# A routed expert stage with eight experts to a group, gate weights in gathered rows, and dense result blocks

### What is the reference?

```python
logits = x @ gate_w.T                              # 1024 x 32
# three of eight groups of logits are kept, the others are set to 0
probs = softmax(masked logits)
topk_w, topk_idx = top_k(probs, 6);  topk_w *= 16
pos = rank of this (token, expert) among all pairs of the expert
slot = expert * 48 + pos if pos < 48 else dropped
xb = buf[:E * C].reshape(32, 48, 256)              # the tokens of each expert
g, u = split(einsum('ech,ehf->ecf', xb, w_gate_up))   # 256 -> 2 x 176
yb = einsum('eci,eih->ech', silu(g) * u, w_down)      # 176 -> 256
out = einsum('tk,tkh->th', topk_w, y_pairs)        # weighted sum of a token's 6 rows
out = out + silu(gs) * us @ ws_down                # shared expert
```

### What was edited?

The expert stage is rebuilt. Slots in the one-hot are dense, 48 to an expert, in four groups of eight experts; the one-hot of a group is made, indexed and turned group by group, the last two inside the loop over pairs. A gathered row is now 288 wide: 256 values and the token's 32 gate weights, so that a slot's weight is picked from the row by a mask of two columns on GpSimd; the weight parts in the index matmul are gone. Seven weight pairs fit in SBUF. The result rows of a pair are written to a ring of four tiles (largest part by ScalarE, remainder by VectorE, two smaller parts by GpSimd) and copied by DMA into 12 dense blocks; the sum over blocks has 12 x 3 matmuls a sequence in place of 16 x 3. The shared expert's products move from GpSimd and ScalarE to VectorE. Two memsets of ones are made as 32-bit words.

```diff
-KT0 = E0 * SLOTC // P
+NPR = E0 // 2
+NBLK = E0 * CAP // P
+RW0 = L + E0
+YW = 3 * L
...
+AHEAD = 7
...
-        OH = R1[:, :].bitcast(BF16).rearrange("p (b e c) -> p b e c", b=B, e=E0)
-        OHT = r2(0, 8192).bitcast(BF16).rearrange("p (k t) -> p k t", k=KT0)
-        Y = r2(8192, 6144).bitcast(BF16).rearrange("p (k s n) -> p k s n", k=KT0, s=3)
-        XG = r2(14336, 1024, "p (s n) -> p s n", s=4)
-        XB = r2(15360, 512, "p (s k n) -> p s k n", s=2, k=LB)
-        base = [0]
+        WGX = R1[:, 0:4 * 1408].rearrange("p (s k f) -> p s k f", s=8, k=LB)
+        WDX = R1[:, 5632:5632 + 2048].rearrange("p (s k n) -> p s k n", s=4, k=2)
+        WDN = XN[:, :, :].rearrange("p b l -> p (b l)").rearrange("p (s k n) -> p s k n", s=4, k=2)
+        def w_up(k):
+            i = k % AHEAD
+            return WG[:, 2 * i:2 * i + 2] if i < NPAIR else WGX[:, 2 * (i - 3):2 * (i - 3) + 2]
+        def w_down(k):
+            i = k % AHEAD
+            if i < NPAIR:
+                return WD[0:HI, 2 * i:2 * i + 2]
+            return WDX[0:HI, 2 * (i - 3):2 * (i - 3) + 2] if i < 5 else WDN[0:HI, 2 * (i - 5):2 * (i - 5) + 2]
+        OH = r2(OHG // 2, 2 * OHG).bitcast(BF16).rearrange("p (g n) -> p g n", g=4)
+        OHTS = [r2(OHG // 2 * g, 1536).bitcast(BF16).rearrange("p (k t) -> p k t", k=3) for g in range(4)]
+        YBASE = 5 * OHG // 2
+        Y = r2(YBASE, NBLK * YW // 2).bitcast(BF16).rearrange("p (k n) -> p k n", k=NBLK)
+        YT = r2(YBASE + 4608, 4 * YW // 2).bitcast(BF16).rearrange("p (s n) -> p s n", s=4)
+        XG = r2(YBASE + 6144, 4 * RW0, "p (s n) -> p s n", s=4)
+        XB = r2(YBASE + 7296, 512, "p (s k n) -> p s k n", s=2, k=LB)
...
+        def ypieces(k):
+            for e in (2 * k, 2 * k + 1):
+                lo = CAP * e
+                while lo < CAP * e + CAP:
+                    hi = min(CAP * e + CAP, lo // P * P + P)
+                    yield SLOTC * (e % 2) + lo - CAP * e, hi - lo, lo // P, lo % P
+                    lo = hi
...
+            sp.wait_ge(job_act, 8)
+            for k in range(NPAIR, AHEAD):
+                load_up(k)
+                if k < 5:
+                    load_down(k)
             sp.wait_ge(ln_ok, LN3)
-            sp.dma_start(rows_d.ap()[1:T + 1, :].rearrange("(b s) l -> s b l", b=B), XN[:, :, :])\
-              .then_inc(rows_out, 16)
-            for k in range(NPAIR, KT0 + 1):
-                if k < KT0:
-                    sp.wait_ge(gu_pe, k - NPAIR + 1)
-                    load_up(k)
-                if k > NPAIR:
-                    sp.wait_ge(y_pe, k - NPAIR)
-                    load_down(k - 1)
-            sp.wait_ge(y_pe, KT0)
+            sp.dma_start(rows_d.ap()[1:T + 1, 0:L].rearrange("(b s) l -> s b l", b=B), XN[:, :, :]).then_inc(rows_out, 16)
+            sp.wait_ge(rows_out, 16)
+            sp.wait_ge(xt_pe, QC)
+            load_down(5)
+            load_down(6)
+            sp.wait_ge(pw_ok, 1)
+            sp.dma_start(rows_d.ap()[1:T + 1, L:RW0].rearrange("(b s) e -> s b e", b=B), EX).then_inc(pw_out, 16)
+            def compact(k):
+                sp.wait_ge(y_ok, k + 1)
+                for row, n, blk, at in ypieces(k):
+                    sp.dma_start(Y[at:at + n, blk, :], YT[row:row + n, k % 4, :]).then_inc(yc_out[blk], 16)
+            for k in range(NPR):
+                if k + AHEAD < NPR:
+                    sp.wait_ge(gu_pe, k + 1)
+                    load_up(k + AHEAD)
+                if k >= 1 and k - 1 + AHEAD < NPR:
+                    sp.wait_ge(y_pe, k)
+                    load_down(k - 1 + AHEAD)
+                if k >= 1:
+                    compact(k - 1)
+            compact(NPR - 1)
...
-            pool.wait_ge(kp_out, 16 * QC)
-            def shared(u):
-                n2, f = divmod(u, 3)
-                m = SHF[f][1]
-                pool.wait_ge(sh_th, u + 1)
-                done(pool.tensor_tensor(SGT[0:m, u % 2, :], SGT[0:m, u % 2, :], THS[0:m, u % 2, :], ALU.mult))
-                pool.tensor_tensor(SA[0:m, f, n2 * 512:n2 * 512 + 512], SGT[0:m, u % 2, :], SUP[0:m, u % 2, :],
-                                   ALU.mult).then_inc(sh_act, 1)
-                pool.wait_ge(sh_act, u + 1)
-            shared(0)
-            shared(1)
-            pool.wait_ge(vl_ok, 1)
-            done(pool.tensor_tensor(EX, EX, VL.rearrange("p (b e) -> p b e", b=B), ALU.mult))
-            w = EX.rearrange("p b (k e) -> p (b k) e", e=2)
-            part = [RH[:, :, :, 2 + 2 * s:4 + 2 * s].rearrange("p b k e -> p (b k) e") for s in range(3)]
-            done(pool.tensor_copy(part[0], w))
-            done(pool.tensor_tensor(w, w, part[0], ALU.subtract))
-            done(pool.tensor_copy(part[1], w))
-            pool.tensor_tensor(part[2], w, part[1], ALU.subtract).then_inc(rh_ok, 1)
-            pool.wait_ge(rh_ok, 1)
-            shared(2)
-            shared(3)
-            shared(4)
-            pool.wait_ge(ix_ok, 1)
+            pool.wait_ge(ot_pe, 4)
+            pool.memset(OH[:, :, B * 8 * CAP:OHG], 0.0).then_inc(const_ok, 1)
             pool.wait_ge(rows_out, 16)
             pool.wait_ge(zrow_out, 16)
-            for k in range(KT0):
+            pool.wait_ge(pw_out, 16)
+            pool.wait_ge(hm_ok, 4)
+            def gather(k):
+                pool.wait_ge(ix_ok, k // 4 + 1)
                 if k >= 4:
                     pool.wait_ge(xb_pe, k - 3)
+                    pool.wait_ge(ws_ok, k - 3)
                 pool.indirect_dma_start(XG[:, k % 4, :], None, rows_d.ap(),
                                         bass.IndirectOffsetOnAxis(ap=IX[:, k:k + 1], axis=0))\
                     .then_inc(xg_in[k % 4], 16)
-                if k == 3:
-                    shared(5)
-            pool.wait_ge(oht_pe, KT0)
-            pool.wait_ge(ix_pe, 1)
+            def wscopy(k):
+                pool.wait_ge(xg_in[k % 4], 16 * (k // 4 + 1))
+                pool.tensor_tensor(WH[:, :], XG[:, k % 4, L + 2 * k:L + 2 * k + 2], HM[:, :], ALU.mult).then_inc(wh_ok, 1)
+                pool.wait_ge(wh_ok, k + 1)
+                pool.tensor_tensor(WS[:, k:k + 1], WH[:, 0:1], WH[:, 1:2], ALU.add).then_inc(ws_ok, 1)
+            def ysmall(k):
+                yt = YT[:, k % 4, :]
+                pool.wait_ge(yr_ok, k + 1)
+                pool.tensor_copy(yt[:, L:2 * L], YR[:, k % 2, :]).then_inc(ym_ok, 1)
+                pool.wait_ge(ym_ok, k + 1)
+                pool.tensor_tensor(yt[:, 2 * L:3 * L], YR[:, k % 2, :], yt[:, L:2 * L], ALU.subtract).then_inc(y_ok, 1)
+            for k in range(4):
+                gather(k)
+            wscopy(0)
+            for k in range(NPR):
+                if k + 4 < NPR:
+                    gather(k + 4)
+                if k + 1 < NPR:
+                    wscopy(k + 1)
+                if k >= 1:
+                    ysmall(k - 1)
+            ysmall(NPR - 1)
+            pool.wait_ge(y_ok, NPR)
...
-                b0 = 2 + 2 * (u % 2)
-                act.activation(THS[0:m, u % 2, :], PS[0:m, b0, :], ACT.Tanh, scale=0.5).then_inc(act_step, 1)
-                act.activation(SGT[0:m, u % 2, :], PS[0:m, b0, :], ACT.Copy, scale=0.5)
-                act.activation(SUP[0:m, u % 2, :], PS[0:m, b0 + 1, :], ACT.Copy)
-                act.wait_ge(act_step, u + 2)
-                act.activation(THS[0:m, u % 2, :], THS[0:m, u % 2, :], ACT.Copy, bias=1.0).then_inc(sh_th, 1)
...
+            def ohcopy(kb):
+                act.wait_ge(oht_pe, kb + 1)
+                act.activation(oht(kb), PS[:, 0, :].bitcast(BF16), ACT.Copy).then_inc(oht_ok, 1)
+            def ybig(k):
+                act.wait_ge(y_pe, k + 1)
+                act.wait_ge(ws_ok, k + 1)
+                if k >= 4:
+                    act.wait_ge(yc_out[ylastblk(k - 4)], 16 * yparts(ylastblk(k - 4)))
+                act.activation(YT[:, k % 4, 0:L], PS[:, 6 + k % 2, 0:L], ACT.Copy, scale=WS[:, k:k + 1]).then_inc(y0_ok, 1)
...
             xbcopy(0)
-            ohcopy(0)
-            ohcopy(1)
-            for k in range(KT0):
+            for k in range(NPR):
                 gate(k)
                 if k >= 1:
                     atcopy(k - 1)
-                if k + 1 < KT0:
+                if k + 1 < NPR:
                     xbcopy(k + 1)
-                if k + 2 < KT0:
-                    ohcopy(k + 2)
-            atcopy(KT0 - 1)
+                if k < NBLK:
+                    ohcopy(k)
+                if k >= 1:
+                    ybig(k - 1)
+            atcopy(NPR - 1)
+            ybig(NPR - 1)
...
+            shared(2)
+            def index(g):
+                pe.wait_ge(const_ok, 11)
+                pe.wait_ge(oh_ok, g + 1)
+                for k in range(4 * g, 4 * g + 4):
+                    for b in range(B):
+                        for eo in range(2):
+                            last = pe.matmul(PS[eo * SLOTC:eo * SLOTC + SLOTC, 1, 256 + 2 * k:258 + 2 * k],
+                                             oh_slots(2 * k + eo, b), RH[:, b, :],
```

(168 more changed lines are left out.)

91 lines of the change are left out of this document (40 added, 51 removed).

### What does the profiler show before the change?

How to read it: one execution, slowest core, us unless ns; L and a number is a source line. 1 busy time by engine, 2 the same in 40 slices (tenths; PEclk the granted TensorE clock), 3 DMA queues, 4 the chain that set the end, 5 groups by cost and what they waited for, 6 DMA issues and landing times.

```text
span 494.2 us, 7223 instructions
## 1 busy us (share of the span) xinstructions
PE 422.6 (86%) x2725; PEld 253.6 (51%) x2725; DVE 293.9 (59%) x601; ACT 166.6 (34%) x288; POOL 154.2 (31%) x221
## 2 busy tenths in 40 slices
PE   0889995869769688699998789889988989899996
PEld 0564443824536344378886544445544545465554
DVE  0588998499917544633547789588857832432212
ACT  1341110133346434200110137457746786311110
POOL 4268998238972210502200210012202222110000
PEclk9999997588859988999999879799979999999999
DMA  7950102200049999550292144255324000000101
GB/s 199 304 158 2 64 32 90 86 1 0 1 124 288 251 258 249 144 171 2 79 159 62 56 96 88 67 98 99 62 39 97 3 4 1 0 1 1 42 1 42
DMA packets 50082, 43.53 MB, mean 88 GB/s; under 512 B 4320, under 2 KB 48768, under 8 KB 50048
## 3 DMA queue, kind: packets, MB, share of 16 engines
q1 hardware_dynamic: 47264, 40.65, 32.0%
q0 software_dynamic: 1056, 2.10, 1.5%
q10 hardware_dynamic: 1728, 0.32, 0.4%
HBM read 36.55 MB, written 6.32 MB: 87 GB/s over the span
## 4 chain that ended last, share of the span: by engine, by line
PE 59%; DMA 16%; DVE 10%; POOL 5%; SPq 4%; ACT 3%; issue 2%; ACTq 1%; DVEq 0%; POOLq 0%
DMA WG<-in_L_ffn_w_gate_up_dram 8%; PE PS L1025 8%; PE PS L1208 6%; DMA R<-qparts_d 6%; PE PS L1171 6%; SPq L342 4%; PE PS L994 4%; PE PS L1067 4%; PE PS L944 3%; PE PS L1052 3%; PE PS L807 3%; PE PS L809 3%; PE PS L808 3%; PE PS L1020 2%; DVE MX L1451 2%
## 5 line engine op out<-in xcount | busy, mean ns | idle before, releaser
L1451 DVE TENSOR_REDUCE MX<-PS 128x2 f32<-128x512 f32 x128 | 84.9, 686 | 24.4 <-PE PS L994 24.3
L693 ACT ACTIVATE R<-PS 128x1024 f32<-128x1024 f32 x64 | 65.4, 1025 | 48.1 <-PE PS L1052 47.9
L994 PE MATMUL PS<-R 72*128 72x256 bf16 x256 | 52.7, 291 | 12.4 <-DMA R<-qparts_d 8.0
L1025 PE MATMUL PS<-R 128*128 128x256 bf16 x384 | 47.0, 275 | 0.0
L1067 PE MATMUL PS<-R 128*32 128x256 f32 x512 | 42.9, 409 | 1.4 <-ACT R L703 1.0
L994 PEld LDWEIGHTS PS<-R 72*128 72x128 bf16 x256 | 19.7, 102 | 43.3 <-DVE MX L1451 19.5
L1052 PE MATMUL PS<-R 75*128 75x256 bf16 x256 | 41.5, 287 | 0.0
L1025 PEld LDWEIGHTS PS<-R 128*128 128x128 bf16 x384 | 37.8, 98 | 5.8
L555 POOL TENSOR_TENSOR X<-X,R 128x256 f32<-128x256 f32 x8 | 5.8, 729 | 107.2 <-ACT R L716 107.2
L420 POOL TENSOR_TENSOR RSB<-RSA,MH 128x2 f32<-128x2 f32 (+2 forms) x20 | 14.2, 711 | 71.7 <-issue 38.5
L944 PE MATMUL PS<-WG,R 128*64 128x352 f32 x128 | 25.2, 517 | 13.1 <-DMA WG<-in_L_ffn_w_gate_up_dram 12.7
(11 more groups left out here) (238 smaller groups left out, 727.6 us busy)
## 6 DMA issues: line engine op xcount, KB each, us to landing
WG<-in_L_ffn_w_gate_up_dram SPq DMA_DIRECT2D x16, 704.0 KB, 12.1
WD<-in_L_ffn_w_down_dram SPq DMA_DIRECT2D x16, 352.0 KB
R<-kparts_d SPq DMA_DIRECT2D x24, 192.0 KB
R<-qparts_d SPq DMA_DIRECT2D x24, 192.0 KB
R<-kpad_d SPq DMA_DIRECT2D x1, 2048.0 KB, 7.8
kparts_d<-SHW SPq DMA_DIRECT2D x4, 384.0 KB, 2.5
qparts_d<-WD SPq DMA_DIRECT2D x4, 384.0 KB, 4.3
CTX<-in_ctx_dram SPq DMA_DIRECT2D x1, 1024.0 KB, 6.7
```

The source lines that it names most:

```text
L693: act.activation(PX[:, G % 4].rearrange("p h m n -> p (h m n)"), PS[:, 2 * (G % 2):2 * (G % 2) + 2, :].rearrange("p a n -> p (a n)"), ACT. ...
L994: last = pe.matmul(PS[:, 4 + H % 2, m * L:m * L + L], QST[b % 3][0:NT, h, m * P:m * P + P], KST[b % 3][0:NT, h, :], start=True, stop=True)
L1025: last = pe.matmul(o, OHT[:, k, b * P:b * P + P], Y[:, k, s, :], start=False, stop=(k == KT0 - 1 and s == 2))
L1451: dve.tensor_reduce(MX[:, H % NH, :], PS[:, 4 + H % 2, :].rearrange("p (m n) -> p m n", m=LB), AX, ALU.max).then_inc(s_max, 1)
```

### What were the times without the change?

| what | value |
|---|---|
| time, median of 3 | 495.93 us |
| profiled execution, its own time | 495.98 us |
| its span | 494.2 us |
| mean granted TensorE clock | 0.93 |
| TensorE matmul busy | 422.6 us (86%), 2725 matmuls |
| VectorE busy | 293.9 us (59%) |
| ScalarE busy | 166.6 us (34%) |
| GpSimd busy | 154.2 us (31%) |
| DMA | 43.53 MB |
| stretch from 140 to 200 us | DMA 244 to 289 GB/s after its first 10 us |

### What happened to the run time?

The edit saved 3.1% of the run time.

The changed kernel took 482.88 us (median of 4 runs, 479.69 to 493.06), the kernel before 497.88 us beside it (4 runs, 495.64 to 504.11). The ratio is 0.9692, 95% interval 0.9593 to 0.9791: faster by 3.1%. On a second chip it took 480.37 us against 500.43 us, ratio 0.9633 (0.9539 to 0.9726). Some runs of either kernel are a few per cent longer at a lower granted clock; the ratios leave them out, the medians do not.

A forecast was written before the change was run, and what follows sets the result against it. The routed expert stage of the first feed-forward was taken to set the time, its loop then at TensorE's pace. From 495.9 us, 14 (earlier sum start, entry included) and 8 (sums) were subtracted: 474 us, range 461 to 487.

The forecast's parts named there:

- its 14 us: Start of the sum matmuls over result blocks: near 201 us instead of 215.1 us, 14 us sooner, entry included.
- Entry: Before the first expert matmul: products and weight split leave the path, one-hots double; start at 137.5 us, 3 us earlier.
- Loop: Expert pairs at TensorE's pace: 51 us, plus about 4 for index steps, about 4 for VectorE stalls, 2 for last copy.
- The queue is almost level with the compute: Expert loop: weights, gathers and copies, some 13 MB at 255 GB/s, about 52 us, beside 51 us of TensorE pairs.
- GpSimd as the new limit: Expert loop: VectorE holds GpSimd up, 5.7 us a pair, loop 91 us, kernel about 505 us; slower given 0.05.
- Sums: Sums over blocks: 36 matmuls for 48 save 1.3 us in each of six sequences, last two unchanged; 8 us.
- Behind the first scores: Attention and last stage, after the sums: the prediction gives no term here, so no change enters its total.

### Why was the prediction right, and where it missed?

The direction and the range held: 474 us with 461 to 487 us was forecast from 495.9 us, 482.9 us was measured (480.4 us on another chip). The forecast gain was 22 us, the measured difference of medians 15.0 us. That the number came so near is in part luck: two terms inside the sum were off by some 10 us each in opposite directions.

The main cause of the gain is that the sum over result blocks starts 16.7 us earlier (196.9 us for 213.6 us; 14 were forecast). Nearly all of it is the earlier start of the loop over expert pairs, at 125.9 us for 140.8 us; the loop itself got only 1.8 us shorter. Two things are shown to make it. First, the one-hots are made group by group, so that two of four are enough to begin, and the streaming of weights starts with the loop. With all four one-hots put back ahead of the first gather the loop started 8.1 us later, the sum 7.6 us later, and the kernel took 495.6 us beside 480.4 us, a part of this at a lower granted clock (median 0.898 against 0.922). Secondly, four more weight pairs lie ready, without which the earlier start would be lost in the loop: with three pairs ahead instead of seven it took 86.3 us instead of 71.0 us (about 3 us of it by a low clock at its end), and the kernel 488.4 us.

The forecast's own terms don't add up to its 14 us. A loop of 61 us from 137.5 us ends at 198.5 us, but 201 us was written. The first matmul over the blocks came at 198.4 us, 16.7 us sooner than before, because the loop began 11.6 us earlier than forecast and took 11.5 us longer up to that matmul.

- Entry, forecast 3 us earlier, measured 15 us in the profile (in other profiles of the changed stage with the same entry the first up matmul came at 127.1 to 130.5 us, so 10 to 15). The mis-sized term: a one-hot of double width was put at twice 2.46 us, and took 3.35 us, twice on this path; and the routing steps ahead of it, put at no gain, ended 5.7 us sooner (the ranks are combined at 107.6 us, before at 113.3 us), a scan among them taking 0.70 us for 1.68 us. The two make 8.8 of the 11.6 us that were missed; the rest is not broken down. In the kernel before, GpSimd's products had held VectorE up. The Trainium skill, SBUF — State Buffer, section "SBUF: two separate sides", states that VectorE and GpSimd share one port pair as an exclusive lock, taken by a VectorE operation with two inputs in SBUF against a GpSimd operation that reads SBUF. The traces agree in kind: the same one-hot took 2.46 us beside GpSimd's products and 1.75 us with them gone, and one of GpSimd's products 2.66 us beside the one-hots and 1.26 us after the last of them. But with the products alone moved to VectorE in the kernel before, the first up matmul came at 141.9 us, 1.1 us later: there the faster operations stood in a longer series and brought nothing. The grouping is worth 8.1 us of the earlier start; even without it the changed kernel's loop began at 135.2 us, 5.6 us before the old one's, and what makes up these was not tested one by one.
- Loop, forecast 61 us at TensorE's pace, measured 71.0 us: this step failed. "The queue is almost level with the compute" was noted, and then the larger of the two was taken. The loop is instead their sum in part: the copies of result rows go through the same queue as the loads, the ring of four tiles stops ScalarE (14.9 us of waits), the last held copy lands at 182 us, 56 us after the loop's start, and five pairs of 3.1 us are still to come. Without the copies the loop took 58.7 us (kernel 472.0 us), without the streamed weights 59.7 us (476.4 us), with six tiles 72.6 us (481.7 us). So copies and streamed weights together cost about 12 us, either of them alone nearly nothing, and the ring's depth is not the cause. Whether it is the copies' place behind the loads or the total of 13.7 MB that holds them stays open, as no run gave the copies a queue of their own.
- GpSimd as the new limit, the strongest way to slower: it didn't come. Its cast took 0.40 us in the loop and not 1.84 us. That this is because VectorE is busy there only about 3 of 10 us is likely, not tested.
- Sums, forecast 8 us: each takes 1.31 us less as forecast, and at the start of the last sequence 7.6 us of it were there: the lead over the kernel before had grown from 16.7 to 24.3 us (245.2 us for 269.5 us). The forecast stopped its count there and took the rest as unchanged. But to the first scores 2.6 us were lost again (from the first sum 62.9 us for 67.9 us, 5.0 us gained). VectorE's maxima and rotations set the pace in this part, TensorE was busy 1.15 us of 4, and the clock fell to 1.2 GHz to 272 us.
- Behind the first scores no change was forecast; in the profiled pair the changed kernel was 9.5 us slower there (6.6 in the attention, 2.9 in the last stage), with longer stretches at 1.2 GHz. This term, put at nothing, is what keeps the kernel from the forecast's 474 us. Whether it is a steady cost stays open. On another chip the changed kernel was granted as much clock as the one before (median 0.922 against 0.914) and took 480.4 us against 500.4 us; on a third the changed kernel with a ring of six tiles was granted less (0.907 against 0.921). The fall of the clock behind the sums stands in every profile of a kernel with the changed stage, some 16 us long, and extra matmuls ahead of the gap did not undo it; the kernel before falls there too, for a shorter time. What makes the later low stretches longer is not shown.

### What carries over to other kernels?

Where one queue carries prefetches and copies that a ring waits for, add both up against the stage and then add the work that is left when the queue runs dry; don't take the larger of the two. A prefetch issued far ahead of need can be in the way of a small copy that is needed now: the copies took a median of 4.2 us to land here, and 2.2 us with no prefetches beside them. Work made in groups pays when the first group releases what limits the stage, here the stream of weights and copies; the loop took the same 70 us whether the later groups stood inside it or ahead of it. And a lead of 24 us in the middle of a kernel is not a gain of 24 us at its end.

### What was not expected of the hardware?

- A VectorE comparison with both inputs in SBUF took 2.46 us for 1536 elements to a partition beside GpSimd's products and 1.75 us without; some small routing operations took two to four times as long in the kernel before as in the changed one, which has no such products on GpSimd (1.23 us and 0.29 us for one cast).
- The issue of one small copy took a median of 0.59 us on SyncE, which makes 24 us for 40 copies: no small matter for the issuing engine either. From 157 to 173 us, with loads ahead in the queue, eight of them took 9.5 us, the longest 2.14 us; without streamed loads none took over 1.15 us.
- Executions of one program differ by more than 2% with the granted clock: the kernel before took 489.98 us at 0.942 and 510.70 us at 0.904 on one chip.
